# Scales laid on the diagonals in two products of 1024 columns for each batch, in place of four of 512

## The chip, the cores and the metric

The kernel runs as one program on the 8 cores of one Trainium2 chip. Its time is the device time of the slowest core, in microseconds. Three runs of the kernel before gave 261.33 to 261.48 us, with a median of 261.47.

## The reference

The input `x` has 4 sequences of 1024 tokens of 512 features. It is normalised; the result goes into two branches whose product is added to `x`:

```python
xn = _layernorm(x, axis=-1)
s = _L0_attn_ref(xn, Wqkv, bqkv, Wo, bo)      # 16 heads of 32, causal, linear position bias, softmax
g = _silu(_L0_ffn_ref(xn, gate_up_packed, gate_up_scales, down_packed, down_scales))
x = x + s * g
```

The feed-forward branch has weights of 4 bits, eight to a 32-bit word, with one scale for each output feature and group of 128 input features:

```python
nib = w[:, :, None] >> shifts & 15
vals = _FP4_LUT[nib].reshape(out_f, in_p * 8)            # 16 values from -6 to 6
w = vals * jnp.repeat(scales.T, 128, axis=1)             # [out, in]
h = silu(x @ w_gate.T) * (x @ w_up.T);  y = h @ w_down.T;  y / rms(y)
```

## The kernel before

Two cores share a sequence; each computes 4 of its 8 query tiles of 128 tokens (512 tokens) and all keys and values that these need. A number that goes into TensorE (PE) is split into a high and a low half of 16 bits, so a product of matrices is three matmuls (line 652).

After a prologue (normalising, values, the first queries and keys) the kernel runs 64 steps, one for each head and query tile, and a tail. A step has the scores of a later tile (PE), the masked maximum (VectorE, DVE, L1062), the exponent (ScalarE, ACT, L868), the turning of the probabilities on PE (L647), their high half (ACT, L844) and low half (DVE, L1008), and the product with the values (PE, L760). Between these, PE works through a plan of matmuls of the projections and the feed-forward branch (L655). The order on each engine is written out by hand; semaphores join the engines.

The 4-bit weights come in 9 batches: six of gate and up, three of down. Batch k is made ready as follows.
- DVE turns the words into 8-bit floats in two halves: L1031, L1032, L1039 for the first, at step `bits_from[k]`, and L1036, L1039, L1044 for the second, two steps later. Their operands lie in SBUF. The semaphore `bits` counts them, and `codes` counts L1044, the last one.
- GpSimd (POOL) lays the scales on diagonals (`lay_scales`, L551): a 128x128 identity times one scale per row, for each of the batch's blocks, up to 16. The identity and the scales are broadcast operands, so that one instruction makes several blocks.
- PE turns and scales a block in one matmul of codes and diagonal (`turn_weights`, L676), four blocks into one PSUM bank, one such bank (a unit) a step. In even steps ACT and DVE make its high and low half straight from PSUM (L844, L1008 on `wgu_sb`); in odd steps ACT copies it out and rounds it (L881, L884) and GpSimd makes the low half (L532). A PSUM bank is taken again two units later, and PE waits for the low half in it (`unit_free`, line 637).

GpSimd's other work in these steps stands in the same queue: low halves of queries and keys (L524), of the hidden layer (L574), and the head output (L562, L566). In each step these come in the order of `for s in range(LAST + 1)` (line 614): what has ended, then the diagonals, then the low half of a staged block, then the head output. DVE has besides the low halves of the attention weights (L997, both inputs in SBUF), one each in steps 7 to 10.

Of the kernel before, what the change touches and what calls it, by code (L numbers as in the profile page):

```python
# [107 lines left out]
def gated_attention_ffn(nc, x, wqkv, colb_t, bv, wo, bo, gu_packed, gu_scales, dn_packed, dn_scales,  # L108
# [31 lines left out]
    batches = [("gu", t, min(4, GU_T - t), KT) for t in range(0, GU_T, 4)]  # L140
# [3 lines left out]
    for _, _, no, ng in batches:  # L144
        scale_at.append(scale_at[-1] + no * ng)
    first_dec = [0]
    for _, _, _, ng in batches:
        first_dec.append(first_dec[-1] + ng)
    DECS = first_dec[-1]
# [27 lines left out]
    bits_from, dec_from = {0: -8, 1: -4}, {0: -8}  # L177
# [15 lines left out]
    DN_AT = -(-(bits_from[GU_BATCHES - 1] + 11) // QT)  # L193
    assert QT * DN_AT - 4 <= bits_from[GU_BATCHES]
    bits_at = {bits_from[k] + 2 * h: (k, h) for k in range(2, len(batches)) for h in range(2)}
    diag_at = {bits_from[k] + q: (k, q) for k in range(2, len(batches)) for q in range(4)}
    dec_at = {dec_from[k] + g: first_dec[k] + g for k in range(1, len(batches)) for g in range(batches[k][3])}
    assert len(dec_at) == DECS - first_dec[1] and len(diag_at) == 4 * (len(batches) - 2)

# [26 lines left out]
    with ExitStack() as ctx:  # L228
# [3 lines left out]
        def sem(name):  # L232
            return ctx.enter_context(nc.semaphore(name))
# [107 lines left out]
        diag_done = sem("diag_done")  # L341
# [82 lines left out]
        def dec_width(d):  # L424
            return batches[batch_of[d]][2] * P

        def dec_dst(d):

            k = batch_of[d]
            kind, first, _, _ = batches[k]  # L430
            g = d - first_dec[k]
            return [wgu_sb[:, k % RING, c, g, 0:dec_width(d)] if kind == "gu" else wdn_sb[:, c, first + g, :]
                    for c in range(2)]
# [75 lines left out]
        def _(pool):  # L509
# [17 lines left out]
            def dec_to_lo(d):  # L527
                if d in staged_no:
                    n = staged_no[d]
                    hi, lo = dec_dst(d)  # L530
                    pool.wait_ge(dec_hi, n + 1)
                    nc.gpsimd.tensor_tensor(lo, staged[:, n % 2, 0:dec_width(d)], hi, ALU.subtract).then_inc(dec_lo, 1)  # L532

            def lay_scales(k, q):

                _, _, no, ng = batches[k]
                n = no * ng // 4
                if q < 2:
                    pool.wait_ge(bits, 5 * k + 3)
                else:  # L540
                    pool.wait_ge(codes, k + 1)
                if q == 0:
                    if k < 2:

                        pool.wait_ge(unit_full, unit["x", NT - 1] + 1)
                        pool.wait_ge(ident16_done, 1)
                        pool.wait_ge(scales_loaded, 32)
                    else:

                        pool.wait_ge(unit_full, unit["dec", first_dec[k - 1] - 1] + 1)  # L550
                nc.gpsimd.tensor_tensor(  # L551
                    diag[k % 2][:, q * n * P:(q + 1) * n * P].rearrange("p (b e) -> p b e", b=n),
                    ident16[:, :].unsqueeze(1).broadcast_to([P, n, P]),
                    scales_in[:, scale_at[k] + q * n:scale_at[k] + (q + 1) * n].unsqueeze(2).broadcast_to([P, n, P]),
                    ALU.mult).then_inc(diag_done, 1)
# [42 lines left out]
                    normalise(tiles[1])  # L598
            pool.wait_ge(bias_in, 16)
            nc.gpsimd.tensor_scalar(bv_sb[:, :], bv_sb[:, :], V_SCALE, None, ALU.mult).then_inc(bias_done, 1)  # L600
            for q in range(4):
                lay_scales(0, q)
            qk_to_lo(0)
            qk_to_lo(1)
# [1 line left out]
            qk_to_lo(2)  # L606
            dec_to_lo(1)
            lay_scales(1, 0)
            dec_to_lo(2)
            lay_scales(1, 1)  # L610
            dec_to_lo(3)
            lay_scales(1, 2)
            lay_scales(1, 3)
            for s in range(LAST + 1):
                for kind, i in ENDED[s]:
                    item(kind, i)
# [19 lines left out]
        def _(pe):  # L636
            def unit_free(u):

                if u - 2 in staged_unit:
                    pe.wait_ge(dec_f32, staged_unit[u - 2] + 1)  # L640
                elif u >= 2:
                    pe.wait_ge(unit_lo, split_no[u - 2] + 1)
# [22 lines left out]
            def turn_weights(d):  # L665

                k, u = batch_of[d], unit["dec", d]
                g = d - first_dec[k]
                _, _, no, ng = batches[k]
                pe.wait_ge(codes, k + 1)  # L670
                pe.wait_ge(diag_done, 4 * (k + 1))
                unit_free(u)
                for b in range(no):
                    block = b * ng + g
                    codes_of = code_bits[:, k % 2, block, :, :].bitcast(F8).rearrange("p q b -> p (q b)")[:, 0:256:2]
                    mm = nc.tensor.matmul(pt[u % 2][:, b * P:(b + 1) * P], codes_of,  # L676
                                          diag[k % 2][:, block * P:(block + 1) * P], start=True, stop=True)
                mm.then_inc(unit_full, 1)
# [99 lines left out]
            def turn_beside(s):  # L778

                if s in OUT_STEP:  # L780
                    turn_output(OUT_STEP[s])
                if s in dec_at:
                    turn_weights(dec_at[s])
# [6 lines left out]
            for kind, i in PROLOGUE:  # L790
                if kind == "x":
                    pe.wait_ge(xn_done[i], 1)
                    fill_transposes(unit[kind, i], lambda k: x_buf[:, i, k * P:(k + 1) * P], KT)
                elif kind == "dec":
                    turn_weights(i)
                else:
                    piece(kind, i)
# [463 lines left out]
```

## Time and profile before

| | |
|---|---|
| median of 3 runs | 261.47 us (261.33 to 261.48) |
| the profiled execution | 260.92 us |
| its span, slowest core | 259.1 us (core 3; the others 257.5 to 259.1) |
| PE busy | 244.0 us, 94% |
| DVE busy | 196.2 us, 76% |
| ACT busy | 175.1 us, 68% |
| POOL busy | 123.5 us, 48% |
| the 36 products of L551 | 34.5 us of POOL, 969 ns in the mean |

The profile is one execution of the program. Its span runs from the first to the last instruction of a core; the rest of the execution's time lies around it. A line such as L551 is a line of the kernel. In a timeline "x2" after a row means that two instructions of one kind are merged, and the length is that of both. What stands in brackets is the idle time of the engine before the instruction, and what ended it.

### The profile page before, as it was taken

What the parts mean: (1) busy time and instruction counts of PE and PEld (TensorE: products, weight loads), DVE (VectorE), ACT (ScalarE), POOL (GpSimd) and SP (SyncE); (2) the same over time, 40 slices, a digit from 0 to 9 for tenths busy, and PEclk for the clock granted to TensorE, in tenths of its full rate; (3) what the DMA queues carried; (4) which work ended last, traced back from release to release, by engine and by line L of the source; (5) the groups of instructions that cost most, each with busy time, mean ns of one, the idle gap of its engine ahead of it and who ended that gap; (6) DMA issues with size and microseconds to landing.
All of it is one profiled execution on the core that took longest, in us unless ns stands there. A gap on an engine that the chain in (4) does not pass through costs nothing.

```text
span 259.1 us, 5454 instructions; the slowest of 8 cores (257.5 to 259.1 us)
## 1 busy us (share of the span) xinstructions
PE 244.0 (94%) x1931; PEld 144.9 (56%) x1931; DVE 196.2 (76%) x430; ACT 175.1 (68%) x314; POOL 123.5 (48%) x141
## 2 busy tenths in 40 slices
PE   8498989999897999999999999999999999999993
PEld 3143544466564666656666666565666656666541
DVE  4558896677799998777878779897879668777244
ACT  3414457568978798866887887968686668678220
POOL 2013978806757366723145864656141140305782
PEclk9779999999999999999999999999999999999999
DMA  7899101220202020232011020202042110400004
GB/s 189 246 292 298 38 0 51 71 58 6 61 3 62 3 61 4 68 102 52 19 45 42 21 60 5 63 6 58 10 136 100 44 51 13 162 3 1 3 1 162
DMA packets 14763, 17.28 MB, mean 67 GB/s; under 512 B 3088, under 2 KB 9360, under 8 KB 14608
## 3 DMA queue, kind: packets, MB, share of 16 engines
q1 hardware_dynamic: 14736, 16.93, 22.7%
q8 instruction: 16, 0.26, 0.4%
q14 instruction: 11, 0.09, 0.1%
HBM read 9.58 MB, written 1.05 MB: 41 GB/s over the span
## 4 chain that ended last, share of the span: by engine, by line
PE 82%; ACT 5%; issue 4%; DVE 3%; DMA 3%; POOL 1%; SPq 1%; ACTq 0%; DVEq 0%; POOLq 0%
PE work L655 47%; PE pt L647 14%; PE ops L760 7%; PE longs L740 4%; PE pt L676 3%; DMA h_region<-in_wqkv 3%; PE work L693 2%; PE longs L774 2%; PE shorts L740 2%; ACT pt_sb L844 1%; PE work L774 1%; PE shorts L774 1%; POOL wgu_sb L532 1%; ACT wqkv_sb L837 1%; DVE pt_sb L1008 1%
## 5 line engine op out<-in xcount | busy, mean ns | idle before, releaser
L1008 DVE SCALAR_TENSOR_TENSOR pt_sb<-pt,pt_sb 128x512 f16<-128x512 f32 (+1 forms) x96 | 54.9, 598 | 26.9 <-ACT pt_sb L844 26.6
L655 PE MATMUL work<-xT,wgu_sb 128*128 128x512 f16 x264 | 64.5, 379 | 0.3 <-POOL wgu_sb L532 0.3
L844 ACT ACTIVATE pt_sb<-pt 128x512 f16<-128x512 f32 (+1 forms) x96 | 46.5, 517 | 13.5 <-PE pt L647 13.4
L868 ACT ACTIVATE scores_sb<-scores_sb,mn 128x256 f32<-128x256 f32 (+1 forms) x64 | 52.8, 825 | 2.5 <-DVE mn L1062 2.4
L647 PE MATMUL pt<-ident,scores_sb 128*128 128x128 f32 x320 | 46.1, 274 | 0.7 <-ACT x_region L881 0.4
L647 PEld LDWEIGHTS pt<-ident,scores_sb 128*128 128x128 f32 x320 | 37.3, 141 | 12.5 <-issue 3.3
L551 POOL TENSOR_TENSOR x_region<-ident,scales_in 128x512 f16<-128x512 f16 (+2 forms) x36 | 34.5, 969 | 20.4 <-DVE code_bits L1039 14.2
L655 PEld LDWEIGHTS work<-xT,wgu_sb 128*128 128x128 f16 x264 | 23.6, 98 | 21.7 <-issue 0.8
L655 PE MATMUL work<-xT,wqkv_sb 128*128 128x512 f16 x144 | 35.1, 379 | 0.6 <-issue 0.6
L1062 DVE CUSTOM_DVE_ANT_0 scores_sb<-longs,dist 128x1024 f32<-128x1024 f32 (+1 forms) x32 | 34.6, 1082 | 0.0
L655 PE MATMUL work<-wqkv_sb,h_region 128*128 128x512 f16 x132 | 31.4, 379 | 0.0
L760 PEld LDWEIGHTS ops<-vals,pt_sb 128*128 128x128 f16 x640 | 28.0, 97 | 4.5
L760 PE MATMUL ops<-vals,pt_sb 128*128 128x66 f16 x640 | 29.8, 193 | 0.0
L574 POOL TENSOR_TENSOR h_region<-th,h_region 128x512 f16<-128x512 f32 x11 | 12.7, 1158 | 34.5 <-ACT h_region L916 34.5
L655 PE MATMUL work<-wqkv_sb,xT 128*128 128x512 f16 x84 | 19.3, 380 | 1.1 <-DVE xT L1006 1.1
L655 PEld LDWEIGHTS work<-xT,wqkv_sb 128*128 128x128 f16 x144 | 13.1, 98 | 12.9 <-issue 0.8
L524 POOL TENSOR_TENSOR qk_nat<-tf,qk_nat 128x512 f16<-128x512 f32 x12 | 14.8, 1235 | 10.4 <-ACT qk_nat L863 10.4
L655 PEld LDWEIGHTS work<-wqkv_sb,h_region 128*128 128x128 f16 x132 | 12.0, 98 | 11.6
L1062 DVE CUSTOM_DVE_ANT_0 scores_sb<-shorts,dist 128x256 f32<-128x256 f32 (+1 forms) x32 | 17.6, 548 | 0.1
L740 PE MATMUL longs<-k,q 128*128 128x512 f16 x64 | 17.3, 353 | 0.0
L532 POOL TENSOR_TENSOR wgu_sb<-x_region,wgu_sb 128x512 f16<-128x512 f32 (+1 forms) x14 | 15.4, 1099 | 3.6 <-ACT wgu_sb L884 3.6
L562 POOL TENSOR_TENSOR xo<-ored,rsum 128x128 f32<-128x128 f32 x16 | 6.7, 420 | 20.0 <-DVE ored L1071 19.9
(86 smaller groups left out, 335.7 us busy)
## 6 DMA issues: line engine op xcount, KB each, us to landing
k<-qk_nat SPq DMA_DIRECT2D x64, 64.0 KB, 2.0
h_region<-in_wqkv SPq DMA_DIRECT2D x12, 256.0 KB, 7.1
q<-qk_nat SPq DMA_DIRECT2D x64, 32.0 KB, 1.9
x_region<-in_x SPq DMA_DIRECT2D x3, 512.0 KB, 9.5
x_region<-in_wo SPq DMA_DIRECT2D x1, 1024.0 KB, 5.5
x_region<-in_x SPq DMA_DIRECT2D x1, 1024.0 KB, 5.0
out<-x_region SPq DMA_DIRECT2D x4, 256.0 KB, 2.2
code_region<-in_gu_packed SPq DMA_DIRECT2D x1, 704.0 KB, 9.1
```

The costliest lines, as they stand in the source:

```text
L524: nc.gpsimd.tensor_tensor(qk_nat[:, buf, 1, cols], tf[:, i % 2, :], qk_nat[:, buf, 0, cols], ALU.subtract).then_inc(qk_lo, 1)
L532: nc.gpsimd.tensor_tensor(lo, staged[:, n % 2, 0:dec_width(d)], hi, ALU.subtract).then_inc(dec_lo, 1)
L551: nc.gpsimd.tensor_tensor(diag[k % 2][:, q * n * P:(q + 1) * n * P].rearrange("p (b e) -> p b e", b=n), ident16[:, :].unsqueeze(1).broadca ...
L574: nc.gpsimd.tensor_tensor(hT[i][:, 1, :], th[:, i % 2, :], hT[i][:, 0, :], ALU.subtract).then_inc(h_lo, 1)
L647: mm = nc.tensor.transpose(pt[u % 2][:, i * P:(i + 1) * P], source(i), ident[:, :])
L655: mm = nc.tensor.matmul(dst, *terms[i], start=(i == 0), stop=(i == n - 1))
L740: mm = nc.tensor.matmul(slots[s % 2][:, c:e], q4[:, h % 2, i * P:(i + 1) * P], k4[:, h % 2, c:e], start=True, stop=True)
L760: mm = nc.tensor.matmul(dst, pt_sb[:, place, c, b * P:(b + 1) * P], vals[:, t, h, :], start=(t == 0 and c == 0), stop=(t == 2 * i + 1 and ...
L844: nc.scalar.activation(dst, src, ACT.Copy, scale=scale).then_inc(unit_hi, 1)
L868: nc.scalar.activation(scores_of[n], scores_of[n], ACT.Exp, bias=mn[:, s % 4:s % 4 + 1], scale=-1.0).then_inc(exp_done, 1)
L1008: nc.vector.scalar_tensor_tensor(out=dst, in0=src, scalar=scale, in1=hi, op0=ALU.mult, op1=ALU.subtract).then_inc(unit_lo, 1)
L1062: nc.vector.tensor_tensor_reduce(scores_of[n], slots[s % 2][:, 0:WIDTH[n]], dist[:, S - WIDTH[n]:S], -SLOPES[s // QT] / QK_SCALE ** 2, 3e3 ...
```

## The change

`lay_scales` is called twice for a batch instead of four times, with twice the blocks (`n`), so a full batch has two instructions of 1024 columns; batch 5 has two of 512 and batch 8 two of 768. In the main loop the second call comes two steps after the first, where four calls stood in four steps one after the other. The first waits for the first half of the decode, the second for `codes`, as the first and third did. In the prologue the second call of batch 1 moves behind `dec_to_lo(3)`. PE counts two instructions for a batch.

```diff
-    diag_at = {bits_from[k] + q: (k, q) for k in range(2, len(batches)) for q in range(4)}
+    diag_at = {bits_from[k] + 2 * q: (k, q) for k in range(2, len(batches)) for q in range(2)}
...
             def lay_scales(k, q):
...
-                n = no * ng // 4
-                if q < 2:
+                n = no * ng // 2
+                if q < 1:
                     pool.wait_ge(bits, 5 * k + 3)
                 else:
                     pool.wait_ge(codes, k + 1)
...
-            for q in range(4):
+            for q in range(2):
                 lay_scales(0, q)
...
             lay_scales(1, 0)
             dec_to_lo(2)
+            dec_to_lo(3)
             lay_scales(1, 1)
-            dec_to_lo(3)
-            lay_scales(1, 2)
-            lay_scales(1, 3)
...
-                pe.wait_ge(diag_done, 4 * (k + 1))
+                pe.wait_ge(diag_done, 2 * (k + 1))
```

GpSimd's queue in the prologue, before: the products of batch 0 and the low halves of queries and keys (L524) behind them.

```order
L551 TENSOR_TENSOR x_region<-ident,scales_in 128x512 [waits ident16_done,scales_loaded,unit_full,bits]
L551 TENSOR_TENSOR x_region<-ident,scales_in 128x512 [waits bits]
L551 TENSOR_TENSOR x_region<-ident,scales_in 128x512 [waits codes] x2
L524 TENSOR_TENSOR qk_nat<-tf,qk_nat 128x512 [waits qk_hi] x2
```

And now:

```order
L551 TENSOR_TENSOR x_region<-ident,scales_in 128x1024 [waits ident16_done,scales_loaded,unit_full,bits]
L551 TENSOR_TENSOR x_region<-ident,scales_in 128x1024 [waits codes]
L524 TENSOR_TENSOR qk_nat<-tf,qk_nat 128x512 [waits qk_hi] x2
```

The four products that PE's first turned block waits for became two.

GpSimd's queue in steps 4 to 8, before. It begins with the third product of batch 2; the product that waits for `unit_full` is the first of batch 3, the two at the end are its third and fourth. L532 is the low half of a staged block, L562 and L566 the head output, L574 the low half of the hidden layer.

```order
L551 TENSOR_TENSOR x_region<-ident,scales_in 128x512 [waits codes]
L524 TENSOR_TENSOR qk_nat<-tf,qk_nat 128x512 [waits qk_hi]
L551 TENSOR_TENSOR x_region<-ident,scales_in 128x512 [waits codes]
L532 TENSOR_TENSOR wgu_sb<-x_region,wgu_sb 128x512 [waits dec_hi]
L562 TENSOR_TENSOR xo<-ored,rsum 128x4x32 [waits o_read,rsum_done]
L566 TENSOR_TENSOR xo<-xo,bv_sb 128x4x32 [waits bias_done,o_norm]
L551 TENSOR_TENSOR x_region<-ident,scales_in 128x512 [waits unit_full,bits]
L524 TENSOR_TENSOR qk_nat<-tf,qk_nat 128x512 [waits qk_hi]
L551 TENSOR_TENSOR x_region<-ident,scales_in 128x512 [waits bits]
L574 TENSOR_TENSOR h_region<-th,h_region 128x512 [waits h_hi]
L551 TENSOR_TENSOR x_region<-ident,scales_in 128x512 [waits codes] x2
```

The same stretch now:

```order
L551 TENSOR_TENSOR x_region<-ident,scales_in 128x1024 [waits codes]
L524 TENSOR_TENSOR qk_nat<-tf,qk_nat 128x512 [waits qk_hi]
L532 TENSOR_TENSOR wgu_sb<-x_region,wgu_sb 128x512 [waits dec_hi]
L562 TENSOR_TENSOR xo<-ored,rsum 128x4x32 [waits o_read,rsum_done]
L566 TENSOR_TENSOR xo<-xo,bv_sb 128x4x32 [waits bias_done,o_norm]
L551 TENSOR_TENSOR x_region<-ident,scales_in 128x1024 [waits unit_full,bits]
L524 TENSOR_TENSOR qk_nat<-tf,qk_nat 128x512 [waits qk_hi]
L574 TENSOR_TENSOR h_region<-th,h_region 128x512 [waits h_hi]
L551 TENSOR_TENSOR x_region<-ident,scales_in 128x1024 [waits codes]
```

The fourth product of batch 2 no longer stands ahead of L532 and the head output, and the second of batch 3 no longer between L524 and L574; the first of batch 3 is twice as long, ahead of L524.

GpSimd's queue at batch 6, around steps 28 to 30, before:

```order
L551 TENSOR_TENSOR x_region<-ident,scales_in 128x512 [waits unit_full,bits]
L574 TENSOR_TENSOR h_region<-th,h_region 128x512 [waits h_hi]
L551 TENSOR_TENSOR x_region<-ident,scales_in 128x512 [waits bits]
L532 TENSOR_TENSOR wgu_sb<-x_region,wgu_sb 128x256 [waits dec_hi]
L562 TENSOR_TENSOR xo<-ored,rsum 128x4x32 [waits o_read,rsum_done]
L566 TENSOR_TENSOR xo<-xo,bv_sb 128x4x32 [waits bias_done,o_norm]
L524 TENSOR_TENSOR qk_nat<-tf,qk_nat 128x512 [waits qk_hi]
L551 TENSOR_TENSOR x_region<-ident,scales_in 128x512 [waits codes] x2
```

And now:

```order
L551 TENSOR_TENSOR x_region<-ident,scales_in 128x1024 [waits unit_full,bits]
L574 TENSOR_TENSOR h_region<-th,h_region 128x512 [waits h_hi]
L532 TENSOR_TENSOR wgu_sb<-x_region,wgu_sb 128x256 [waits dec_hi]
L562 TENSOR_TENSOR xo<-ored,rsum 128x4x32 [waits o_read,rsum_done]
L566 TENSOR_TENSOR xo<-xo,bv_sb 128x4x32 [waits bias_done,o_norm]
L524 TENSOR_TENSOR qk_nat<-tf,qk_nat 128x512 [waits qk_hi]
L551 TENSOR_TENSOR x_region<-ident,scales_in 128x1024 [waits codes]
```

The product between L574 and L532 is gone from there; it is part of the one ahead of L574.

## Rows read from the trace of the kernel before

**Rows 1.** The page: busy time, share of the span, instructions of each engine.

```profile
PE 244.0 (94%) x1931; PEld 144.9 (56%) x1931; DVE 196.2 (76%) x430; ACT 175.1 (68%) x314; POOL 123.5 (48%) x141
```

**Rows 2.** Waits of PE: who waited for whom, us in total, times, longest.

```profile
PE pt L676 <- DVE wgu_sb L1008: 2.1, 2, 1.6
```

**Rows 3.** Busy time by stretch, columns: us, engines (instructions), clock, DMA.

```profile
104.00:160.00 56.00, 56.00 (x499) 35.83 (x498) 45.06 (x105) 44.54 (x81) 27.58 (x34) 1.00 0.18 48
```

**Rows 4.** Groups of POOL by form: busy us, mean ns, idle before.

```profile
L551 POOL TENSOR_TENSOR x_region<-ident,scales_in 128x512 f16<-128x512 f16 x28 | 28.8, 1040 | 18.7 <-DVE code_bits L1039 12.5 <-DVE code_bits L1044 6.1
...
L551 POOL TENSOR_TENSOR x_region<-ident,scales_in 128x256 f16<-128x256 f16 x4 | 2.4, 610 | 0.0
```

**Rows 5.** Single lines of DVE: durations in ns, min/median/max, first and last start.

```profile
L1039 DVE SCALAR_TENSOR_TENSOR code_bits<-raised,code_bits x9: 293/425/1262, 31.2 to 168.2; 128x256 uint32<-128x256 uint32 x7, 128x128 uint32<-128x128 uint32 x1, 128x192 uint32<-128x192 uint32 x1
...
L1044 DVE TENSOR_SCALAR code_bits<-code_bits x9: 294/427/1423, 34.8 to 173.5; 128x512 uint32<-128x512 uint32 x7, 128x256 uint32<-128x256 uint32 x1, 128x384 uint32<-128x384 uint32 x1
...
L997 DVE SCALAR_TENSOR_TENSOR wqkv_sb<-h_region,wqkv_sb x12: 678/685/1305, 6.8 to 84.9; 128x512 f16<-128x512 f32 x12
```

**Rows 6.** Timeline 35 to 50 us: start, length, engine, line, [idle before <-releaser].

```profile
35.32 2.08 POOL L551 TENSOR_TENSOR x_region<-ident,scales_in 128x512 f16<-128x512 f16 x2 [1.52 <-DVE code_bits L1044]
...
37.51 0.38 PE L676 MATMUL pt<-x_region,code_bits 128*128 128x128 f16 x4 [0.70 <-issue]
...
48.47 1.15 POOL L532 TENSOR_TENSOR wgu_sb<-x_region,wgu_sb 128x512 f16<-128x512 f32 x1 [0.59 <-ACT wgu_sb L884]
...
49.77 0.59 PE L655 MATMUL work<-xT,wgu_sb 128*128 128x512 f16 x2 [0.31 <-POOL wgu_sb L532]
```

**Rows 7.** Timeline 70 to 80 us, around batch 3.

```profile
71.22 0.56 DVE L1039 SCALAR_TENSOR_TENSOR code_bits<-raised,code_bits 128x256 uint32<-128x256 uint32 x1
...
71.87 1.04 POOL L551 TENSOR_TENSOR x_region<-ident,scales_in 128x512 f16<-128x512 f16 x1 [0.36 <-DVE code_bits L1039]
...
72.66 0.80 DVE L997 SCALAR_TENSOR_TENSOR wqkv_sb<-h_region,wqkv_sb 128x512 f16<-128x512 f32 x1
...
73.14 1.34 POOL L524 TENSOR_TENSOR qk_nat<-tf,qk_nat 128x512 f16<-128x512 f32 x1 [0.24 <-ACT qk_nat L863]
...
75.58 0.68 DVE L1090 SCALAR_TENSOR_TENSOR th<-th,work 128x512 f32<-128x512 f32 x1
...
77.54 1.16 POOL L574 TENSOR_TENSOR h_region<-th,h_region 128x512 f16<-128x512 f32 x1 [2.06 <-ACT h_region L916]
77.56 1.42 DVE L1044 TENSOR_SCALAR code_bits<-code_bits 128x512 uint32<-128x512 uint32 x1
...
78.90 0.68 DVE L1008 SCALAR_TENSOR_TENSOR wgu_sb<-pt,wgu_sb 128x512 f16<-128x512 f32 x1
...
79.72 0.38 PE L676 MATMUL pt<-x_region,code_bits 128*128 128x128 f16 x4 [1.64 <-DVE wgu_sb L1008]
```

**Rows 8.** Timeline 140 to 146 us, around batch 6.

```profile
141.36 1.04 POOL L551 TENSOR_TENSOR x_region<-ident,scales_in 128x512 f16<-128x512 f16 x1
...
142.35 0.68 POOL L532 TENSOR_TENSOR wgu_sb<-x_region,wgu_sb 128x256 f16<-128x256 f32 x1
...
142.46 0.62 ACT L863 CAST qk_nat<-tf 128x512 f16<-128x512 f32 x1
142.50 0.67 DVE L1036 TENSOR_SCALAR code_bits<-code_region 128x256 uint32<-128x256 uint32 x1
...
143.51 0.52 POOL L566 TENSOR_TENSOR xo<-xo,bv_sb 128x128 f32<-128x128 f32 x1
143.75 0.57 DVE L1044 TENSOR_SCALAR code_bits<-code_bits 128x512 uint32<-128x512 uint32 x1
...
144.00 1.33 POOL L524 TENSOR_TENSOR qk_nat<-tf,qk_nat 128x512 f16<-128x512 f32 x1
...
144.24 0.41 DVE L1008 SCALAR_TENSOR_TENSOR wgu_sb<-pt,wgu_sb 128x256 f16<-128x256 f32 x1
...
144.80 0.27 PE L676 MATMUL pt<-x_region,code_bits 128*128 128x128 f16 x2
```

More of the change, by code:

```diff
@@ L195, in gated_attention_ffn @@
     bits_at = {bits_from[k] + 2 * h: (k, h) for k in range(2, len(batches)) for h in range(2)}
-    diag_at = {bits_from[k] + q: (k, q) for k in range(2, len(batches)) for q in range(4)}
+    diag_at = {bits_from[k] + 2 * q: (k, q) for k in range(2, len(batches)) for q in range(2)}
     dec_at = {dec_from[k] + g: first_dec[k] + g for k in range(1, len(batches)) for g in range(batches[k][3])}
-    assert len(dec_at) == DECS - first_dec[1] and len(diag_at) == 4 * (len(batches) - 2)
+    assert len(dec_at) == DECS - first_dec[1] and len(diag_at) == 2 * (len(batches) - 2)
     unit = {}
```

## The prediction

> **What bounds the kernel now.** I read the busy line first. TensorE (PE) works 94% of the span and GpSimd (POOL) 48% [rows 1], so what GpSimd saves in busy time is worth nothing by itself; only where PE stands still can the change act. The waits of PE come next: its longest wait after the first loads is 2.1 us in two pieces, for VectorE's (DVE) L1008 on `wgu_sb`, the low half of a turned block of weights [rows 2]. Then the stretches: between 104 and 160 us PE is busy for all of 56.00 us [rows 3]. From there any delay given to PE moves the end by its full length, and any gain as well.
>
> What delays L1008? The rows by form and by line answer it. A product of 512 columns takes 1.040 us on GpSimd and one of 256 takes 0.610 us [rows 4], and VectorE's decode instructions L1039 and L1044 and its split L997, whose operands all lie in SBUF, have medians of 0.425, 0.427 and 0.685 us but maxima of 1.262, 1.423 and 1.305 us [rows 5]. The timeline shows when. L1044 starts at 77.56, just after GpSimd's L574 (77.54, 1.16 us long), and ends at 78.98, 0.28 after L574's end [rows 7]. L997 starts at 72.66 while a product of 512 columns runs from 71.87 to 72.91, and ends at 73.46, 0.55 after it [rows 7]. So such an instruction stands still until the GpSimd instruction in progress has ended; L997 needs 0.55 more then, L1044 0.28; for L1039, which is built alike, I take 0.25. The other way round, L524 asks at 73.14, gets through when L997 ends at 73.46, and ends 1.02 later at 74.48 [rows 7]. VectorE's L1008 and L1062, which read PSUM, run beside GpSimd at their usual length. This is the place where a longer GpSimd instruction can cost time.
>
> The Trainium skill, SBUF — State Buffer, section "Who interferes with whom", says the same as a rule: VectorE in a two-port mode, or with two SBUF inputs, shares a port pair with GpSimd, the first to issue holds it for its whole instruction and the other blocks. The 1.42 us of L1044 agree with it. It speaks against this change, because the instruction that holds the pair becomes twice as long.
>
> **One product of 1024 columns.** From 256 to 512 columns the time grows by 0.430 us, 1.68 ns a column [rows 4]; 1024 columns are then 1.040 + 512 x 1.68 ns = 1.90 us. Two of 512 back to back take 2.08 us [rows 6]. That is the upper end, 1.90 the lower; I take 1.90, since the growth is measured. The order shows 18 products for 36, the waits on `bits` and `codes` where they were: the first half follows the first half of the decode, the second half the last decode instruction, L1044. What changes is what lies between.
>
> The Trainium skill, GPSIMD Engine Reference, section 3.1, gives about 2.6 cycles an element at 1.2 GHz for two-input work. For 512 columns that makes an estimate of 1.11 us, where rows 4 have 1.040; for 1024 it makes 2.22 us, and the sum below would be about +1.5 us. The measured rows decide.
>
> **Term 1, prologue, batch 0: -0.18 us.** PE's first turned block waits 0.70 us and starts at 37.51, 0.11 after the last two products (35.32, 2.08 long) end at 37.40 [rows 6]. One product of 1.90 ends at 37.22. PE gains 0.18 (nothing if it takes 2.08). The next wait of PE (0.31 us at 49.77) is for the low half L532 at 48.47, which itself waited for ScalarE's cast after a PE block [rows 6], so it moves along. The longer first product of batch 1 delays the third low half by some 0.5 us, but its buffer isn't asked for before that L532: nothing.
>
> **Term 2, batch 3 (70 to 80 us): +0.55 us.** One product fewer stands ahead of the head output, so GpSimd is free when L1039 runs at 71.22; its 0.56 becomes about 0.43 and ends at 71.65. The product starts 0.09 later, as now (71.78, 71.87), and runs from 71.74 to 73.64. L997 comes up at about 72.5, finds GpSimd in the product, and ends at 73.64 + 0.55 = 74.19 instead of 73.46: VectorE is 0.73 late. (Now GpSimd is through at 72.91.) What follows on VectorE is back to back, so the up product L1090 ends near 76.99 instead of 76.26, and the second half of the decode, L1036, L1039, L1044, begins near 77.5. L574 needs what L1090 makes, rounded by ScalarE; it started at 77.54 and can be at most 0.73 later, 78.27. Wherever it falls, it falls between two of the three decode instructions. At 77.54 L1039 is stopped until 78.70, ends near 78.95, and L1044 ends 0.46 after it at 79.41. At 78.27 L1044 waits until 79.43 and ends at 79.71. Now it ends at 78.98: +0.43 to +0.73, and I take +0.55. L1008 follows L1044 (78.90 to 79.58) and PE's L676 follows L1008 by 0.14 (79.72) [rows 7]; PE's stall of 1.64 us grows by 0.55. What is late next is ScalarE, which waits for PE there, so nothing absorbs it.
>
> **Term 3, batch 6 (140 to 146 us): +0.5 us.** Here it isn't the length but the place. Before, a product (141.36, 0.99 to the next start) stands ahead of L532, L562, L566 and L524. Now it is part of the earlier one, ahead of L574. So L532 starts at 141.36 and L566 at 143.51 - 0.99 = 142.52, ending near 142.95. L1036 (142.50) meets L566 and ends 0.14 after it, as it does after L532 now (143.03, 143.17), near 143.09; L1039 then runs free to about 143.54. But L524 needs only ScalarE's L863, which ends at 143.08: it asks at 143.15 and gets in behind L1039, ahead of L1044, where it came after L1044's start before (144.00). It ends 1.02 after L1039, at 144.56, and L1044 0.28 later at 144.84 instead of 144.32. L1008 moves from 144.24 to 144.76 and PE's L676, 0.15 behind L1008's end (144.65, 144.80), to 145.32 [rows 8]: +0.52. If L1036 wins against L566, all is some 0.13 earlier: +0.39. I take +0.5.
>
> **Other batches: nothing.** In batches 4, 5, 7 and 8 the two products of a half stood back to back or moved in stretches in which VectorE has only instructions that read PSUM. In batch 2 the second half of the decode meets less GpSimd work and gains 0.2, but PE waits for ScalarE right after. Low halves and head outputs come up to 0.9 us sooner or later, steps ahead of their readers.
>
> Sum: -0.18 + 0.55 + 0.5 = +0.87 us. The profiled execution took 260.92 us (span 259.1), so 261.8; it lies 0.55 under the median of 261.47 of the timed runs; added to that, the sum gives 262.3.
>
> **Rivals.**
> - *Faster: VectorE gets ahead of L574.* If L997 doesn't stand for the whole long product (GpSimd gives way inside it), VectorE keeps the 0.13 that it gains at L1039, and L1044 starts near 77.43, before L574. It then ends near 77.86, L1008 at 78.46, and PE starts at 78.6 in place of 79.72: -1.1. With terms 1 and 3 that is -0.8, 260.7. For it: the race at 77.54 and 77.56 is decided by 0.02 us. Against it: L997 and L1044 ended only behind the GpSimd instruction in each case above.
> - *Only one of the collisions costs.* Term 3 is decided by an order of L524 and L1044, term 2 by L574. One without the other leaves +0.3 to +0.4: 261.8. For it: both rest on gaps of 0.1 to 0.4 us. Against: in both the order of asking is the program's.
> - *No effect on PE but term 1*: 261.3. For it: GpSimd is half idle. Against: L1008 stands right before PE's stall.
> - *Slower still: the product is as long as two*, 2.08 us, or longer. Term 1 goes, term 2 grows by 0.18 where L574 follows L1090: +1.2 to +1.5, 262.8. For it: nothing here has 1024 columns. Against: the forms grow evenly.
>
> **How the numbers follow.** The forecast holds 0.50, the faster rival 0.13, one collision alone 0.22, term 1 alone 0.07, slower still 0.08. A difference under 0.2% (0.52 us) can't be told from none. The forecast's own range is -0.18 + 0.43 + 0.39 = +0.64 to -0.18 + 0.73 + 0.52 = +1.07, 262.1 to 262.5. To hold 8 in 10 the range takes in one collision alone and most of term 1 alone and of the slowest case: 261.2 to 262.8. Slower holds forecast and slowest case, less a little for terms that come out small: 0.56. Same holds the two small cases and that remainder: 0.30. Faster: 0.14, the faster rival and a little for what else may fall well.
>
> **What would show it.** A product of 1024 columns at 1.90 us; PE's first L676 0.18 earlier; L997 near 72.5 about 1.7 us long; L1044 of batch 3 no longer the long one by itself but L1039 or it; PE's wait there at 2.1 to 2.2 instead of 1.64; L1044 of batch 6 about 1.26 long, and a new PE wait of about 0.5 before its second staged block. The forecast is wrong if L997 keeps its 0.8 us, or if L1044 starts ahead of L574.

## The result and the profile after

The changed kernel took 263.72 us (median, 263.50 to 264.12), the kernel before, on the same chip, 261.48. The ratio is 1.0084, with a 95% interval of 1.0068 to 1.0100: slower by 2.24 us. The sign was forecast (+0.87 us), the size was not, and 263.72 lies above the range, which ended at 262.8.

The profiled execution after took 264.12 us with a span of 262.3 us (core 5). In some executions a pair of cores ran at a lower clock throughout, whatever the kernel; they are left out of every comparison here. In the kernel after the lines behind 600 are two lower: L676 is L674, L655 L653, L647 L645, L1008 L1006, L1039 L1037, L1044 L1042, L997 L995, L1090 L1088 (in the experiments they shift again by a few). The page's busy line, which answers to [rows 1], and the row of granted clock in its 40 slices:

```profile
PE 245.2 (93%) x1931; PEld 145.9 (56%) x1931; DVE 198.1 (76%) x430; ACT 175.3 (67%) x314; POOL 121.4 (46%) x123
...
PEclk9769999999997999999999999999999999999999
```

POOL has the 18 instructions fewer and 2.1 us less work. PE has the same 1931 matmuls and yet 1.2 us more busy time. A "7" stands in the thirteenth slice (78.7 to 85.2 us), where the page of before has a 9. The products by form, to be held against [rows 4]:

```profile
L551 POOL TENSOR_TENSOR x_region<-ident,scales_in 128x1024 f16<-128x1024 f16 x14 | 26.5, 1892 | 21.6 <-DVE code_bits L1037 13.5 <-DVE code_bits L1042 8.0
L551 POOL TENSOR_TENSOR x_region<-ident,scales_in 128x768 f16<-128x768 f16 x2 | 2.9, 1466 | 1.7 <-DVE code_bits L1037 1.7
L551 POOL TENSOR_TENSOR x_region<-ident,scales_in 128x512 f16<-128x512 f16 x2 | 2.1, 1036 | 0.0
```

A product of 1024 columns takes 1.892 us; 1.90 was worked out. The prologue, against [rows 6]:

```profile
36.33 1.89 POOL L551 TENSOR_TENSOR x_region<-ident,scales_in 128x1024 f16<-128x1024 f16 x1 [1.67 <-DVE code_bits L1042]
...
38.32 0.38 PE L674 MATMUL pt<-x_region,code_bits 128*128 128x128 f16 x4 [0.51 <-issue]
```

PE waits 0.51 us there instead of 0.70. Batch 3, against [rows 7]:

```profile
72.48 1.89 POOL L551 TENSOR_TENSOR x_region<-ident,scales_in 128x1024 f16<-128x1024 f16 x1 [1.25 <-DVE code_bits L1037]
...
73.26 1.66 DVE L995 SCALAR_TENSOR_TENSOR wqkv_sb<-h_region,wqkv_sb 128x512 f16<-128x512 f32 x1
74.33 1.61 POOL L524 TENSOR_TENSOR qk_nat<-tf,qk_nat 128x512 f16<-128x512 f32 x1
...
78.41 1.15 POOL L574 TENSOR_TENSOR h_region<-th,h_region 128x512 f16<-128x512 f32 x1 [2.48 <-ACT h_region L914]
78.43 1.42 DVE L1037 SCALAR_TENSOR_TENSOR code_bits<-code_region,code_bits 128x256 uint32<-128x256 uint32 x1
79.88 0.43 DVE L1042 TENSOR_SCALAR code_bits<-code_bits 128x512 uint32<-128x512 uint32 x1
80.22 0.68 DVE L1006 SCALAR_TENSOR_TENSOR wgu_sb<-pt,wgu_sb 128x512 f16<-128x512 f32 x1
...
81.06 0.38 PE L674 MATMUL pt<-x_region,code_bits 128*128 128x128 f16 x4 [2.09 <-DVE wgu_sb L1006]
```

VectorE's split is held for 1.66 us by the long product and ends 0.55 behind it; the low half of the hidden layer, L574, now stops L1037, and L1042 follows at its usual length. PE's stall is 2.09 us (2.09 or 2.10 on all eight cores) where it was 1.64. Batch 6, against [rows 8]:

```profile
145.94 1.39 POOL L524 TENSOR_TENSOR qk_nat<-tf,qk_nat 128x512 f16<-128x512 f32 x1 [0.24 <-ACT qk_nat L861]
146.35 1.27 DVE L1042 TENSOR_SCALAR code_bits<-code_bits 128x512 uint32<-128x512 uint32 x1
...
147.54 0.41 DVE L1006 SCALAR_TENSOR_TENSOR wgu_sb<-pt,wgu_sb 128x256 f16<-128x256 f32 x1
...
148.10 0.27 PE L674 MATMUL pt<-x_region,code_bits 128*128 128x128 f16 x2 [0.51 <-DVE wgu_sb L1006]
```

L524 is ahead of L1042, which is 1.27 us long, and PE has a new wait of 0.51.

So far this is the forecast. The rest stands behind PE's stall. Stretches of one microsecond of core 5, and below them two of core 0, with the same stall (columns as in [rows 3]; the third number from the end is the granted clock):

```profile
81.00:82.00 1.00, 0.94 (x8) 0.62 (x9) 1.00 (x5) 0.53 (x1) 1.00 (x1) 0.96 0.47 119
82.00:83.00 1.00, 1.00 (x5) 0.72 (x4) 1.00 (x3) 0.97 (x3) 0.48 (x2) 0.50 0.32 80
83.00:84.00 1.00, 1.00 (x6) 1.00 (x6) 0.72 (x2) 1.00 (x3) 1.00 (x2) 0.50 0.25 64
84.00:85.00 1.00, 1.00 (x5) 0.51 (x4) 0.62 (x1) 0.77 (x2) 0.77 (x2) 0.50 0.00 0
85.00:86.00 1.00, 1.00 (x5) 0.44 (x4) 0.86 (x3) 0.67 (x2) 0.00 (x0) 0.83 0.00 0
```

```profile
82.00:83.00 1.00, 1.00 (x10) 0.90 (x9) 1.00 (x2) 1.00 (x3) 0.52 (x1) 1.00 0.41 100
...
84.00:85.00 1.00, 0.92 (x10) 0.48 (x8) 0.94 (x2) 1.00 (x3) 0.46 (x2) 1.00 0.00 0
```

On core 5 the granted clock falls to 0.50 (1.2 GHz) after the stall and is back at 1.00 from 86 us on; by the clock column it is low for some 3.4 us in all. The same eight transposes, after and then before:

```profile
82.57 1.91 PE L645 MATMUL pt<-ident,scores_sb 128*128 128x128 f32 x8
```

```profile
80.92 1.04 PE L647 MATMUL pt<-ident,scores_sb 128*128 128x128 f32 x8
```

Cores 2 to 7 do this, cores 0 and 1 keep the full clock; what sets those two apart is not shown. Reading the start of PE's next turned block against the one behind the stall gives the price: 81.06 to 86.66 on core 5, 5.60 us (5.59 or 5.60 on all six); 80.73 to 84.90 on core 0, 4.17 us; and 4.16 or 4.17 on all eight cores before (79.72 to 83.89 on core 3). The slow stretch costs 1.43 us.

A measure without the scatter of the first loads is what is left of a core's span from its first turned block on ("the rest"): 262.3 - 38.32 = 223.98 for core 5 after, 259.1 - 37.51 = 221.59 for core 3 before. Kernels with the long product in the prologue start that block 0.19 us earlier, which is taken off below wherever a rest is turned into a gain or loss; the rests themselves are given as they are. Before, the eight rests lie at 221.47 to 221.67, in the middle 221.6.

### The profile page after: what moved, and what is told of

Same layout as the page of the kernel before. It is cut to its first block, busy times and chain, and to the rows that moved or that the text cites. A ratio compares the mean times of both kernels' runs of the same rounds, so it can differ in the third digit from the quotient of the medians.

```text
span 262.3 us, 5436 instructions; the slowest of 8 cores (260.0 to 262.3 us)
## 1 busy us (share of the span) xinstructions
PE 245.2 (93%) x1931; PEld 145.9 (56%) x1931; DVE 198.1 (76%) x430; ACT 175.3 (67%) x314; POOL 121.4 (46%) x123
## 4 chain that ended last, share of the span: by engine, by line
PE 79%; DVE 7%; issue 4%; ACT 3%; DMA 3%; POOL 2%; SPq 1%; DVEq 0%; ACTq 0%; POOLq 0%
PE work L653 44%; PE pt L645 14%; PE ops L758 6%; PE longs L738 4%; DMA h_region<-in_wqkv 3%; PE pt L674 3%; PE longs L772 2%; DVE pt_sb L1006 2%; PE work L691 2%; PE shorts L738 2%; POOL wgu_sb L532 1%; PE work L772 1%; PE shorts L772 1%; DVE code_bits L1037 1%; DVE wqkv_sb L995 1%
## 5 line engine op out<-in xcount | busy, mean ns | idle before, releaser
L1006 DVE SCALAR_TENSOR_TENSOR pt_sb<-pt,pt_sb 128x512 f16<-128x512 f32 (+1 forms) x96 | 54.9, 598 | 27.8 <-ACT pt_sb L842 27.4
L653 PE MATMUL work<-xT,wgu_sb 128*128 128x512 f16 x264 | 65.2, 382 | 0.3 <-POOL wgu_sb L532 0.3
L645 PE MATMUL pt<-ident,scores_sb 128*128 128x128 f32 x320 | 47.0, 277 | 0.9 <-ACT x_region L879 0.6
L645 PEld LDWEIGHTS pt<-ident,scores_sb 128*128 128x128 f32 x320 | 38.2, 143 | 12.9 <-issue 3.4
L551 POOL TENSOR_TENSOR x_region<-ident,scales_in 128x1024 f16<-128x1024 f16 (+2 forms) x18 | 31.5, 1750 | 23.3 <-DVE code_bits L1037 15.2
L653 PEld LDWEIGHTS work<-xT,wgu_sb 128*128 128x128 f16 x264 | 23.8, 98 | 22.1 <-issue 1.5
L653 PE MATMUL work<-xT,wqkv_sb 128*128 128x512 f16 x144 | 35.1, 379 | 0.6 <-issue 0.6
L653 PE MATMUL work<-wqkv_sb,h_region 128*128 128x512 f16 x132 | 31.4, 379 | 0.0
L574 POOL TENSOR_TENSOR h_region<-th,h_region 128x512 f16<-128x512 f32 x11 | 12.7, 1158 | 34.2 <-ACT h_region L914 34.2
L653 PE MATMUL work<-wqkv_sb,xT 128*128 128x512 f16 x84 | 19.2, 379 | 1.1 <-DVE xT L1004 1.1
L653 PEld LDWEIGHTS work<-xT,wqkv_sb 128*128 128x128 f16 x144 | 13.1, 98 | 12.9 <-issue 0.8
L524 POOL TENSOR_TENSOR qk_nat<-tf,qk_nat 128x512 f16<-128x512 f32 x12 | 15.0, 1250 | 10.0 <-ACT qk_nat L861 10.0
L653 PEld LDWEIGHTS work<-wqkv_sb,h_region 128*128 128x128 f16 x132 | 12.0, 98 | 11.6
L532 POOL TENSOR_TENSOR wgu_sb<-x_region,wgu_sb 128x512 f16<-128x512 f32 (+1 forms) x14 | 15.8, 1132 | 3.9 <-ACT wgu_sb L882 3.9
L674 PE MATMUL pt<-x_region,code_bits 128*128 128x128 f16 x132 | 13.0, 218 | 3.8 <-DVE wgu_sb L1006 3.1
```

What stands on the lines that cost most here:

```text
L524: nc.gpsimd.tensor_tensor(qk_nat[:, buf, 1, cols], tf[:, i % 2, :], qk_nat[:, buf, 0, cols], ALU.subtract).then_inc(qk_lo, 1)
L551: nc.gpsimd.tensor_tensor(diag[k % 2][:, q * n * P:(q + 1) * n * P].rearrange("p (b e) -> p b e", b=n), ident16[:, :].unsqueeze(1).broadca ...
L645: mm = nc.tensor.transpose(pt[u % 2][:, i * P:(i + 1) * P], source(i), ident[:, :])
L653: mm = nc.tensor.matmul(dst, *terms[i], start=(i == 0), stop=(i == n - 1))
L1006: nc.vector.scalar_tensor_tensor(out=dst, in0=src, scalar=scale, in1=hi, op0=ALU.mult, op1=ALU.subtract).then_inc(unit_lo, 1)
```

## Experiments

Two theories at first. **Clock**: the four effects on positions are the forecast ones, and the missing 1.4 us is the fall of TensorE's clock, which the 2.1 us stall brings and the 1.64 us stall does not. **Long products**: GpSimd's longer instructions cost a little in every batch. In the diffs PARTS[k] is the number of products of batch k; nine times 4 is the kernel before, nine times 2 the changed one, and each product or wait count goes by it, as in the first diff.

### One batch put back

```diff
-    diag_at = {bits_from[k] + 2 * q: (k, q) for k in range(2, len(batches)) for q in range(2)}
+    diag_at = {bits_from[k] + 4 // PARTS[k] * q: (k, q) for k in range(2, len(batches)) for q in range(PARTS[k])}
...
+PARTS = [2, 2, 2, 4, 2, 2, 2, 2, 2]
```

> The changed kernel, with batch 3 alone laid again in four products of 512 columns at its old places. Theory C (the clock): the changed kernel's extra 2.24 us is -0.19 (first block) + 0.51 (PE's stall before the block of step 9, 1.64 to 2.10 us) + 1.43 (PE at 1.2 GHz for 3.2 us behind that stall) + 0.53 (batch 6). Without the long product ahead of L995 the stall is back at about 1.64 and the clock stays at 2.4 GHz, so this gives +0.3 us over the kernel before, 261.8. Rival P (the longer products cost time wherever they stand, the low clock is only a companion): seven of eight batches still have them, so most of the 2.24 stays, +1.7 or more.

Ratio 1.0010 (0.9988 to 1.0033), +0.26 us. The clock is at 1.00 on all eight cores, and the stall is the old one:

```profile
PE pt L675 <- DVE wgu_sb L1007: 2.6, 3, 1.6
```

One batch out of nine takes back 2 of the 2.24 us. Long products as such are out; -0.19 + 0.53 = +0.34 is what the two other terms make.

### Batch 3 alone

```diff
-PARTS = [4, 4, 4, 4, 4, 4, 4, 4, 4]
+PARTS = [4, 4, 4, 2, 4, 4, 4, 4, 4]
```

> The kernel before, with batch 3 alone in two products of 1024 columns. Theory C: PE's stall of step 9 grows to 2.1 to 2.4 us, the clock falls on most cores, and the kernel takes +0.5 to +0.7 and +1.43, about +2.0 us, 263.5: nearly all of the loss from one batch of nine. Rival P: one batch of nine, +0.2 to +0.6 us.

Ratio 1.0077 (1.0053 to 1.0102), +2.0 us. The profile has six cores that can be read: the stall is 2.09 or 2.10 us, and on five of the six the clock fell behind it (rest 223.64 to 223.77, +2.1); core 6 kept it (222.19, +0.6).

```profile
PE pt L677 <- DVE wgu_sb L1009: 2.6, 2, 2.1
```

### Batch 6 alone

```diff
-PARTS = [4, 4, 4, 4, 4, 4, 4, 4, 4]
+PARTS = [4, 4, 4, 4, 4, 4, 2, 4, 4]
```

> The kernel before, with batch 6 alone in two products of 1024 columns. Theory C: L524 comes ahead of the last decode instruction of batch 6 there and holds it, PE gets a wait of 0.5 us near 145 us, the stall of step 9 stays at 1.64 and the clock at 2.4 GHz: +0.5 us, 262.0. Rival: PE's work hides it, no change.

Ratio 1.0013 (0.9999 to 1.0027), +0.34; by the rests (221.99 to 222.11) +0.47. The only new wait of PE is this one, and the clock stays at 1.00:

```profile
146.82 0.27 PE L677 MATMUL pt<-x_region,code_bits 128*128 128x128 f16 x2 [0.50 <-DVE wgu_sb L1009]
```

Term 3 stands by itself at its forecast size.

### The stall filled with matmuls that nothing reads

In the changed kernel, seven matmuls into a bank that is free ahead of the block of step 9:

```diff
+                if d == 9:
+                    pe.wait_ge(*bank_free(("up", 1)))
+                    for _ in range(7):
+                        nc.tensor.matmul(bank_of(("up", 1))[:, :], xT[:, 0, 0, 0:P], xT[:, 0, 1, 0:512],
+                                         start=True, stop=True)
                 pe.wait_ge(codes, k + 1)
```

> The changed kernel, with 7 matmuls of 512 columns (1.5 us) that nobody reads put into PE's stall before the block of step 9; they write the bank that the next item overwrites. Theory C: the stall stays as long in all, but PE is idle for only about 0.6 us of it, the clock stays at 2.4 GHz and the 1.43 us are gone: +0.8 us over the kernel before, 262.3. Rival Q (PE runs slowly behind the stall for another reason, such as operands that come late): the extra matmuls give nothing back, +2.2 us, 263.7.

Ratio 1.0030 (1.0008 to 1.0053), +0.78: 1.4 us come back with every long product in place and the block no earlier. PE stands still for 0.59 us instead of 2.09, and the clock holds on all eight cores:

```profile
79.65 0.38 PE L680 MATMUL pt<-x_region,code_bits 128*128 128x128 f16 x4 [0.59 <-DVE wgu_sb L1012]
```

```profile
82.00:83.00 1.00, 1.00 (x6) 0.43 (x5) 0.34 (x3) 1.00 (x3) 0.92 (x3) 1.00 0.02 2
```

The rests, 222.49 to 222.79, are those of cores 0 and 1 of the changed kernel (222.6 and 222.5).

### A longer stall without long products

In the kernel before, a VectorE reduction of 400 columns behind L1044 of batch 3:

```diff
                                             ALU.logical_shift_right).then_inc(codes, 1)
+                    if k == 3:
+                        nc.vector.tensor_reduce(spare[:, :], dist[:, 0:400], AX.X, ALU.max)
```

> The kernel before, with one VectorE reduction of 400 columns that nobody reads behind the last decode instruction of batch 3; all products stay at 512 columns. It makes PE's stall of step 9 about 0.5 us longer. Theory C: the clock falls with it on most cores, +0.5 +1.43, about +1.9 us, 263.4. Rival P (the low clock needs the long products): +0.5 us, 262.0.

Ratio 1.0084 (1.0065 to 1.0104), +2.2: as slow as the change, with GpSimd's products as before (a part of it has another source, below). The stall is 2.11 or 2.12 us, and the clock fell on all eight cores:

```profile
79.59 0.59 PE L678 MATMUL pt<-x_region,code_bits 128*128 128x128 f16 x4 [2.11 <-POOL x_region L553]
...
153.30 1.16 POOL L526 TENSOR_TENSOR qk_nat<-tf,qk_nat 128x512 f16<-128x512 f32 x1 [1.90 <-ACT qk_nat L865]
153.31 1.43 DVE L1041 SCALAR_TENSOR_TENSOR code_bits<-raised,code_bits 128x256 uint32<-128x256 uint32 x1
...
156.37 0.38 PE L678 MATMUL pt<-x_region,code_bits 128*128 128x128 f16 x4 [0.73 <-DVE pt_sb L1010]
```

On core 5 the block comes 0.48 us later and the next one, 85.16 - 79.59 = 5.57 us on, another 1.40. The first row names GpSimd's L553, but VectorE's low half on `wgu_sb` ends at 79.44, 0.15 ahead of the block (0.14 before), so it is that wait which grew. The last row is a wait at 156 us that the kernel before hasn't. Ahead of it L1041 starts 0.01 us behind L526 and stands 1.43 us; in the kernel before the same pair starts the other way round (L1039 at 152.00, L524 at 152.02), and L1039 takes 0.42. The wait adds 0.73 on the seven cores that have it (rests of 224.27 to 224.50, +2.7); core 4, without it, has a rest of 223.47, +1.9 as expected.

Together the last two settle the missing part: what brings the fall is PE standing still, with long products or without them. The next runs ask whether the stall can be taken away, and the time with it.

### The weight splits two steps later

The stall waits on VectorE, so its splits L997, one each in steps 7 to 10, were moved away (ScalarE's halves of them, a step ahead of each, move along), in three kernels: the changed one, the kernel before with long products in the prologue alone, and the changed one with batch 6 in four.

```diff
-SPLIT_FROM = 6
+SPLIT_FROM = 8
```

> The changed kernel, with the four splits of the attention weights (L995) moved from steps 7 to 10 to steps 9 to 12 (SPLIT_FROM 8). Theory C: the long product of batch 3 then meets no VectorE instruction that it stops, the decode is through before L574, PE's stall of step 9 all but goes (-1.64), the clock stays, and batch 6 still costs 0.53: -0.19 -1.64 +0.53 = -1.3 us against the kernel before, 260.2; up to +0.7 of that comes back if the splits in steps 11 and 12 make PE wait. Rival (the long product itself slows VectorE, whatever runs beside it): the stall stays near 2 us, +1 to +2.

> The kernel before, with batches 0 and 1 in two products and the splits in steps 9 to 12. Theory C: -0.19 (first block) and -1.64 (stall of step 9), no cost at batch 6: -1.8 us, 259.7; up to +0.7 of that comes back if the splits in steps 11 and 12 make PE wait. Rival (the stall of step 9 has another cause than the splits and L574): -0.2.

> The changed kernel, with the splits in steps 9 to 12 and batch 6 back in four products. Theory C: long products cost nothing where no split and no L524 meets them, so this is the same as the kernel before with two products in the prologue and late splits, -1.8 us, 259.7, within 0.2. Rival (length costs everywhere): 0.5 or more above that one.

All three missed: 1.0014 (0.9996 to 1.0032), 0.9999 (0.9986 to 1.0011), 1.0001 (0.9985 to 1.0017). The stall went, the clock held, and the time stayed. In the second kernel PE waits elsewhere:

```profile
79.91 1.07 PE L646 MATMUL pt<-ident,scores_sb 128*128 128x128 f32 x8 [0.41 <-DVE pt_sb L1007]
90.04 0.38 PE L675 MATMUL pt<-x_region,code_bits 128*128 128x128 f16 x4 [0.57 <-DVE pt_sb L1007]
92.44 0.38 PE L675 MATMUL pt<-x_region,code_bits 128*128 128x128 f16 x4 [0.24 <-DVE wgu_sb L1007]
```

By the rests the first and the third, which differ in batch 6 alone, stand 0.49 us apart (221.93 and 221.44 in the middle): term 3 once more. The third lies 0.3 below the second (221.73): by the rests, long products gain a little where VectorE doesn't run into them. With the 0.19 taken off, the third is 0.35 us ahead of the kernel before; the times, 1.0001, don't show it.

### The block of step 9 behind both pieces of its step

```diff
-                    if n == 0 and prob_units(s - 1) < 2:
+                    if n == (len(PLAN[s]) - 1 if s == 9 else 0) and prob_units(s - 1) < 2:
                         turn_beside(s)
```

In the kernel before with long products in the prologue, and in the changed kernel whole:

> The kernel before with the two products of 1024 columns in batches 0 and 1 alone, and with the turned block of step 9 moved on TensorE behind the second piece of that step (a piece is four matmuls of 512 columns, 0.86 us from start to start) instead of ahead of it. Clock theory and the position sums: the first block comes 0.19 us earlier; in step 9 the second piece runs inside what was the 1.64 us stall, so the stall is about 0.8 and all that follows comes 0.86 earlier; the granted clock stays at 1.00 through 72 to 98 us. Sum -1.05 us, ratio 0.996. Rival (given back, as in the two runs with later splits): what reads the block comes no earlier, so VectorE or ScalarE makes TensorE wait in steps 10 to 12, and the ratio is 0.999 to 1.000 with new waits there.

> The changed kernel whole (all products in twos), with the turned block of step 9 behind the second piece of that step. Clock theory: the second piece fills 0.86 us of the 2.1 us stall, which becomes about 1.25; that is shorter than the stall of 1.64 behind which the clock stayed, so the granted clock stays at 1.00 and the 1.43 us of the slow stretch go as well: 2.3 us less than the changed kernel, which is -0.19 + 0.51 + 0.53 - 0.86 = 0.0 against the kernel before, ratio 1.000. If the clock fell for another reason than the length of the stall, only the 0.86 goes: ratio about 1.0055.

1.0005 (0.9993 to 1.0016) and 1.0029 (1.0018 to 1.0039). The first came out as its rival. The second, +0.76 us, lies between its two expectations: the 1.43 of the clock came back, the 0.86 of the moved piece did not. Its PE rows, then its stretch from 72 to 98 us, then that stretch before:

```profile
80.49 0.38 PE L675 MATMUL pt<-x_region,code_bits 128*128 128x128 f16 x4 [1.24 <-DVE wgu_sb L1007]
81.10 0.27 PE L739 MATMUL shorts<-k,q 128*128 128x256 f16 x1 [0.22 <-DVE mn L1061]
84.66 0.38 PE L675 MATMUL pt<-x_region,code_bits 128*128 128x128 f16 x4 [0.31 <-DVE pt_sb L1007]
```

```profile
72.00:98.00 26.00, 24.16 (x207) 14.78 (x205) 24.30 (x51) 21.14 (x40) 14.54 (x14) 1.00 0.12 31
```

```profile
72.00:98.00 26.00, 24.28 (x223) 15.47 (x222) 24.35 (x52) 21.64 (x40) 15.50 (x17) 1.00 0.12 32
```

The next block still comes 4.17 us later (80.49 to 84.66), whatever PE did in between. VectorE is busy for 24.30 of these 26 us, as long as PE. What PE finishes sooner it waits for again, and all three waits end on VectorE. That VectorE's full queue sets the pace here is how I read it; it is argued from these rows and not shown by itself.

### The splits four steps earlier

`SPLIT_FROM = 2`, in the kernel before with long products in the prologue, and in the changed kernel with batch 6 in four:

> The kernel before with the two products of 1024 columns in batches 0 and 1 alone, and the four weight splits in the loop (L837 on ScalarE, L997 on VectorE) at steps 2 to 5 instead of 6 to 9. Theory that VectorE's work paces TensorE between 64 and 82 us (it is busy for 11.85 of the 12 us from 70 to 82 in the kernel before): four times 0.69 us leave that stretch for one in which VectorE has 1.5 us free in every 6, so the stall of 1.64 us shrinks below 0.5 and is not given back: -0.19 - 1.2 or more, ratio 0.9935 to 0.995. Rival (every such move is given back): new waits of TensorE at steps 2 to 6 or 9 to 12 as large as what is saved, ratio 0.999 to 1.001.

> The changed kernel with batch 6 alone in four products and the four weight splits at steps 2 to 5 instead of 6 to 9. Pacing theory: as the run beside it, ratio 0.9935 to 0.995, since the long product of batch 3 costs VectorE 0.5 us in a stretch that has room for it then, and the clock stays at 1.00. If the long products cost wherever they are, 0.5 us more than the run beside it or over 1.0 us more with the clock fallen.

The first: 1.0034 (1.0020 to 1.0047), slower (+0.9 us; by the rests, 221.92 to 222.11, only +0.2). The 1.64 us stall is gone, and these waits (among others) are new; below them stand the stretch that holds most of them and the same stretch before:

```profile
64.87 0.38 PE L675 MATMUL pt<-x_region,code_bits 128*128 128x128 f16 x4 [0.47 <-DVE pt_sb L1007]
67.53 0.38 PE L675 MATMUL pt<-x_region,code_bits 128*128 128x128 f16 x4 [0.50 <-DVE wgu_sb L1007]
...
69.59 0.66 PE L646 MATMUL pt<-ident,scores_sb 128*128 128x128 f32 x4 [0.49 <-ACT x_region L880]
```

```profile
62.00:72.00 10.00, 8.25 (x68) 4.72 (x69) 6.84 (x18) 8.92 (x17) 6.71 (x7) 1.00 0.15 39
```

```profile
62.00:72.00 10.00, 9.24 (x82) 5.40 (x80) 7.64 (x19) 8.92 (x17) 7.31 (x9) 1.00 0.16 41
```

PE works 0.99 us less in these 10 us, though VectorE is busy for 6.84 of them only. So the saved time came back where VectorE was far from full, and a full VectorE can't be the whole reason why it comes back. What sets the pace there stays open.

The second has only two times, 261.49 and 261.82 (the kernel before, measured beside it: 261.46 to 262.34), too few for a ratio; its rests (221.58 to 221.85) are 0.3 below the first's, and its clock stays at 1.00 with a long product in batch 3. No version found is faster than the kernel before by more than the measurement can tell.

## Why the prediction was wrong

- **Durations**: 1.892 us for 1.90. Right.
- **Waits read**: the 2.1 us of [rows 2] is the sum of two waits, of 1.64 and 0.47 us, and only the first is the stall of term 2.
- **Term 1**, -0.18: measured -0.19 (0.51 instead of 0.70).
- **Term 2**, +0.55 at the stall: measured +0.45 there (2.09 for 1.64) and +0.51 in the block's position. The mechanism is the one told, the split held by the product and a decode instruction held by L574. VectorE was only 0.53 us late at the up product L1088, not 0.73.
- **Term 3**, +0.5: measured +0.53 in the changed kernel, +0.47 alone, +0.49 between two others. The order is the one told, L524 ahead of the last decode instruction.
- **Sum of positions**: +0.85 worked from these, forecast +0.87. It is near what is measured where the clock doesn't fall: +0.76 by the rests of cores 0 and 1, +0.78 and +0.76 in the runs with the filled stall and the moved block.
- **The step that failed** is the pricing of the stall in term 2, "so nothing absorbs it", with the sentence it rests on: "any delay given to PE moves the end by its full length". The stall was priced at its length, and what the clock does behind it was put at nothing without a reason; the one clock that the prediction has in its rows, that of [rows 3], reads 1.00. It cost another 1.43 us on six of eight cores, through the granted clock. 0.85 + 1.43 = 2.28, against 2.24 measured. No rival held this, so the range ended too low; its slowest case, 262.8, came from the product's length.

The other half of that sentence fell as well: "and any gain as well". Seven kernels took PE's stall away or shortened it by moving other work, and none was measurably faster than the kernel before. PE's full stretch from 104 us on [rows 3] does not speak for the stall at 78 to 80 us, around which, from 72 to 98 us, VectorE is busy for 24.35 of 26 and PE for 24.28.

The profile of before carried the warning. Its prologue has a longer wait of PE, from 7.61 to 11.14 us, and the clock falls inside it (core 3: two timeline rows, the second of the same form at the full clock, then stretches):

```profile
11.14 5.30 PE L693 MATMUL work<-wqkv_sb,xT 128*128 128x512 f16 x12 [3.54 <-ACT xT L844]
...
31.46 2.75 PE L655 MATMUL work<-wqkv_sb,xT 128*128 128x512 f16 x12
```

```profile
9.00:10.00 1.00, 0.00 (x0) 0.00 (x0) 0.27 (x1) 0.66 (x2) 0.00 (x0) 0.79 1.06 277
10.00:11.00 1.00, 0.00 (x0) 0.00 (x0) 0.42 (x1) 1.00 (x2) 0.00 (x0) 0.50 0.94 336
...
16.00:17.00 1.00, 1.00 (x6) 0.37 (x4) 0.00 (x0) 0.52 (x1) 0.00 (x1) 0.80 1.02 367
```

The 0.79 of the first stretch puts the fall at about 9.6, some 2.0 us after PE stopped. Seven cores of the kernel before lose the clock inside or just behind such waits, of 2.48 to 3.58 us. Core 6 loses it at about 8.0, ahead of its long wait and behind two shorter ones with 0.63 us of work between them:

```profile
6.89 0.63 PE L647 MATMUL pt<-ident,x_region 128*128 128x128 f32 x4 [1.47 <-DVE x_region L991]
7.79 0.92 PE L647 MATMUL pt<-ident,x_region 128*128 128x128 f32 x4 [0.27 <-DVE x_region L991]
```

```profile
8.00:9.00 1.00, 0.72 (x4) 0.32 (x2) 0.34 (x1) 0.12 (x1) 0.00 (x0) 0.52 0.81 160
```

So the length of one wait is not all that counts. From a stall of 1.64 that kept the clock on every core and waits of 2.48 and less that lost it, a stall forecast at 2.2 had to be given a rival with half the clock behind it. The rows bear on its price too: the twelve matmuls take 5.30 us on core 3 and twelve of the same form 2.75 at the full clock, so my estimate for a step of 4.17 us of nearly full PE work, run partly at half the clock, is a microsecond or two. The Trainium skill, TensorE: Matmul & The Clock Gate, section "Part 1: The HAM clock gate", says that the default state is throttled, that activity releases the throttle, and that the number of matmuls run at the low clock differs between runs of one kernel. The trace agrees on the release: the clock fell while PE stood still and came back, at about 16.4, with PE at work since 11.14. Of the spread it shows a like one between cores: six of eight cores of one program fell behind the same 2.1 us.

## What to carry to other kernels

A stall of TensorE that grows is priced twice: at its growth, and at what the clock does behind it; look in the profile, on every core, for the longest stall that kept the clock and for the shortest waits that lost it. A stall taken away by moving work is not yet a gain: in seven kernels of seven nearly all of it came back as smaller waits. An engine as full as TensorE around the stall (here VectorE, from 72 to 98 us) is one sign of it, but the time also came back where VectorE was busy for 6.84 of 10 us, so the busy share alone doesn't tell. One long instruction in place of two short ones on GpSimd cost nothing that the rests show in seven of nine batches. It cost half a microsecond where a VectorE instruction with its operands in SBUF ran into it (batch 3), and as much where the new order let another GpSimd instruction in ahead of VectorE's (batch 6).

## What the runs showed of the hardware

A stall of 1.64 us left the clock at 1.00 on all eight cores of the kernel before; with 2.09 to 2.12 us it fell on 6 of 8 cores (the change), 5 of the 6 that can be read (batch 3 alone) and 8 of 8 (the added reduction), for 1.34 to 1.44 us each time (from one turned block to the next, 5.51 to 5.61 us against 4.17). At this step no run had a stall between 1.64 and 2.09 us. With matmuls in the stall that nothing reads, which left 0.59 us of it, the clock stayed on all eight. So with the same stall of 2.09 or 2.10 us two cores of one program were 1.43 us apart one block later, and the slowest core decides.

VectorE instructions with their operands in SBUF that met a GpSimd instruction ended 0.14 to 0.55 us behind its end: 1.66 us for a split that takes 0.68 otherwise, 1.27 and 1.42 us for decode instructions that take 0.43.
